# A recommendation tower with one-hot picks: slabs of 512 samples, one-hots by chunk from ids in PSUM, and a single operand buffer

**Profile.** One profiled execution on the slowest core, in us unless ns is written; L12 is line 12 of the kernel. 1 busy time (PEld: TensorE's weight loads), 2 busy tenths in 40 slices (PEclk: granted clock), 3 DMA queues, 4 the chain that ended last, 5 costly groups with the idle time before them and its releaser, 6 DMA issues.

```text
span 440.0 us, 13589 instructions
## 1 busy us (share of the span) xinstructions
PE 364.3 (83%) x6156; PEld 324.5 (74%) x6156; DVE 232.7 (53%) x203; ACT 170.2 (39%) x283; POOL 319.2 (73%) x276
## 2 busy tenths in 40 slices
PE   1778679779889997979899797997899699987747
PEld 1767669768869897768788697886878489776636
DVE  4779939662739373662738365392838238431010
ACT  2334426251623552251523434262533316343422
POOL 5888878877878777787878787787878778776000
PEclk9998999998998998998989898999999889999997
DMA  6967432242423323232422313332333323222000
GB/s 153 323 209 230 101 81 78 64 98 52 87 74 72 74 60 94 61 91 52 83 69 74 77 49 91 77 78 64 75 83 69 78 57 87 51 50 51 0 3 2
DMA packets 25758, 36.53 MB, mean 83 GB/s; under 512 B 8651, under 2 KB 19668, under 8 KB 25701
## 3 DMA queue, kind: packets, MB, share of 16 engines
q0 software_dynamic: 8704, 17.84, 16.3%
q1 hardware_dynamic: 16708, 17.71, 16.0%
q10 hardware_dynamic: 288, 0.11, 0.1%
HBM read 35.63 MB, written 0.01 MB: 81 GB/s over the span
## 4 chain that ended last, share of the span: by engine, by line
POOL 55%; PE 21%; issue 17%; DMA 3%; ACT 2%; DVE 1%; DVEq 0%; ACTq 0%
POOL rows L182 55%; PE layer L530 5%; PE dots L491 4%; PE pick L475 4%; PE pick L476 3%; DMA rows<-in_tbl,index 3%; PE pick L530 2%; PE turned L455 2%; PE zturn L502 1%; DMA index<-in_ids 0%; ACT h L315 0%; ACT h L317 0%; ACT packed L300 0%; DVE onehot L414 0%; ACT eT L289 0%
## 5 line engine op out<-in xcount | busy, mean ns | idle before, releaser
L182 POOL DMA_INDIRECT rows<-in_tbl,index x272 | 319.0, 1173 | 85.0 <-issue 81.7
L414 DVE TENSOR_TENSOR onehot<-ids_of,row_of 128x1024 fp32r<-128x1024 int32 (+1 forms) x160 | 196.1, 1270 | 108.7 <-PE pick L476 103.1
L475 PE MATMUL pick<-onehot,hi 128*128 128x256 f32 x672 | 185.8, 310 | 26.0 <-DVE lo L423 11.3
L476 PE MATMUL pick<-onehot,lo 128*128 128x256 f32 x672 | 177.3, 297 | 2.4 <-issue 2.4
L475 PEld LDWEIGHTS pick<-onehot,hi 128*128 128x128 f32 x672 | 138.8, 206 | 30.7 <-DVE lo L423 11.6
L476 PEld LDWEIGHTS pick<-onehot,lo 128*128 128x128 f32 x672 | 139.1, 207 | 4.1 <-issue 4.1
L280 ACT COPY pickedT<-pick 128x256 f32<-128x256 f32 x80 | 29.9, 373 | 168.9 <-PE pick L476 168.8
L491 PE MATMUL dots<-eT 128*27 128x27 f32 x4096 | 55.1, 197 | 13.5 <-issue 9.8
L455 PE MATMUL turned<-ident,rows 128*128 128x128 f32 x272 | 45.9, 287 | 22.2 <-DMA rows<-in_tbl,index 22.0
L491 PEld LDWEIGHTS dots<-eT 128*27 128x27 f32 x4096 | 45.7, 108 | 24.5 <-issue 21.5
L431 DVE STREAM_TRANSPOSE pairs<-dots 128x864 f32<-128x864 f32 x16 | 17.3, 1083 | 82.8 <-PE dots L491 82.8
(11 more groups left out here) (26 smaller groups left out, 83.7 us busy)
## 6 DMA issues: line engine op xcount, KB each, us to landing
ids_of<-in_picked_ids SPq DMA_DIRECT2D x80, 128.0 KB
rows<-in_tbl,index POOLq DMA_INDIRECT x272, 3.4
pickedT<-in_picked SPq DMA_DIRECT2D x4, 512.0 KB, 6.4
eT<-in_picked SPq DMA_DIRECT2D x4, 512.0 KB, 6.4
pickedT<-in_picked SPq DMA_DIRECT2D x2, 640.0 KB, 4.0
w1s<-in_w SPq DMA_DIRECT2D x1, 768.0 KB
w2s<-in_w SPq DMA_DIRECT2D x1, 512.0 KB
index<-in_ids SPq DMA_DIRECT2D x1, 202.5 KB, 6.4
```

The source lines that it names most:

```text
L182: pool.indirect_dma_start(rows[:, n % 2, a, :], None, tables[f], bass.IndirectOffsetOnAxis(ap=index[:, n, f:f + 1].bitcast(U32), axis=0),) ...
L414: nc.vector.tensor_tensor(onehot[:, i % RING, 0:n, :], ids_of[:, at % ID_SLOTS, :].unsqueeze(1).to_broadcast([128, n, UNIT]), row_of[:, ch ...
L475: nc.tensor.matmul(bank[:, 0:UNIT], hi[:, part], onehot[:, i % RING, c, :], start=first, stop=False)
L476: op = nc.tensor.matmul(bank[:, 0:UNIT], lo[:, part], onehot[:, i % RING, c, :], start=False, stop=last)
```

**Timings so far.**

- time, median of 3: 442.51 us
- the profiled execution: its own time, its span: 441.79 us, 440.0 us
- mean granted clock of TensorE, as a share of full speed: 0.953
- busy: TensorE matmul: 364.3 us (83%)
- busy: VectorE: 232.7 us (53%)
- busy: ScalarE: 170.2 us (39%)
- busy: GpSimd (issue of the gathers): 319.2 us (73%)
- chain that ended last, by engine: GpSimd 55%, TensorE 21%, issue 17%, DMA 3%

**Task.**

```python
# 2048 samples, 27 features, embeddings of 128 floats, 16 dense inputs; all float32
e = stack([tbl_f[ids[:, f]] for f in range(27)], axis=1)      # [2048, 27, 128]
dot = einsum('bnd,bmd->bnm', e, e)                            # all pairs of each sample
z = the 351 entries of dot with i < j                         # [2048, 351]
h = concatenate([z, dense_ctx], axis=1)                       # [2048, 367]
h = maximum(h @ W_top1 + b_top1, 0)                           # [2048, 512]
h = maximum(h @ W_top2 + b_top2, 0)                           # [2048, 256]
y = h @ W_top3                                                # [2048, 1]
# tables: 10 have 1000 or 1250 rows and are "picked"; 17 (the others) are "gathered"
```

**Modification.**

- Picks are made for 512 samples (a slab) rather than 256 (a unit); a matmul of a pick has 512 columns and fills a whole PSUM bank. There is one pick bank rather than two.
- ScalarE copies the ids of a feature from SBUF into one of two PSUM banks and in doing so turns them into floats; VectorE compares that bank with one row number per partition, chunk by chunk, 512 elements at a time, with a one-input instruction. Before, it compared ids and row numbers, both in SBUF, with a two-input instruction over 1024 or 1280 elements.
- `eT` is single. The dots of tile n stand right behind the last bank of tile n, and no longer between the turns of tile n+1.
- The whole first slab (all ten features) is picked before the dots of tile 0; tile 0 is turned after the seventh feature. Picks end with tile 11 rather than tile 14. The pair turns use the bank of the layers.

```diff
-BUNCHES = 2
-BUNCH = max(CHUNKS) // BUNCHES
-PER_TILE = NP * BUNCHES // UNIT_TILES
-EARLY = NP // 2 * BUNCHES
-BEFORE_DOTS = 4
+
+BUNCH = 2
+SLAB_BUNCHES = ALL // BUNCH
+PICKS = {0: (0, 0, 0, 0, 0, 4), 1: (3, 3, 3, 2, 2, 0), 2: (3, 3, 3, 2, 2, 0), 3: (3, 3, 2, 2, 2, 0)}
+for tile in range(SLAB_TILES, TILES - SLAB_TILES):
+    PICKS[tile] = (3 if tile % 2 else 2, 2, 2, 2, 2, 0)
+for tile in range(TILES - SLAB_TILES, TILES):
+    PICKS[tile] = (0, 0, 0, 0, 0, 0)
 RING = 3
-ID_SLOTS = 4
+ID_SLOTS = 2
 RAW = 4
+TURN_EARLY = 6
 
...
+        ids_of = sb("ids_of", [128, ID_SLOTS, SLAB], I32)
         rows = sb("rows", [128, 2, NG, DIM])
         hi = sb("hi", [128, ALL * DIM], F32R)
         lo = sb("lo", [128, ALL * DIM], F32R)
-        onehot = sb("onehot", [128, RING, BUNCH, UNIT], F32R)
-        pickedT = sb("pickedT", [128, 2, NP, UNIT])
-        eT = sb("eT", [128, 2, TILE, FEATURES])
+        onehot = sb("onehot", [128, RING, BUNCH, SLAB], F32R)
+        pickedT = sb("pickedT", [128, 2, NP, SLAB])
...
         turned = [pb(f"turned{k}") for k in range(2)]
         dots = pb("dots", 2)
-        pick = [pb(f"pick{k}") for k in range(2)]
+        idb = [pb(f"idb{k}") for k in range(2)]
+        pick = pb("pick")
         layer = pb("layer")
-        zturn = pb("zturn")
 
...
 
-            u, k, part = i // (NP * BUNCHES), i // BUNCHES % NP, i % BUNCHES
-            n = CHUNKS[k] // BUNCHES
-            return u, k, range(FIRST[k] + part * n, FIRST[k] + (part + 1) * n)
-
-        def trip_of_unit(u):
...
+            def copy_ids(i):
+                if i < SLABS * NP:
+                    act.wait_ge(ids_loaded[i % ID_SLOTS], 16 * (i // ID_SLOTS + 1))
+                    if i >= 2:
+                        act.wait_ge(onehot_ready, bunches_to(i - 1))
+                    nc.scalar.copy(idb[i % 2][:, :], ids_of[:, i % ID_SLOTS, :]).then_inc(ids_copied, 1)
+
             picks_seen = [0]
 
             def copy_picks(count):
                 for i in range(picks_seen[0], picks_seen[0] + count):
-                    u, k, _ = bunch(i)
-                    if i % BUNCHES == BUNCHES - 1:
-                        if u >= 2 and k == 0:
-                            act.wait_ge(picked_placed, UNIT_TILES * (u - 1))
+                    s, k, chunks = bunch(i)
+                    if chunks.stop == FIRST[k] + CHUNKS[k]:
+                        copy_ids(s * NP + k + 2)
+                        if s >= 2 and k == 0:
+                            act.wait_ge(picked_placed, SLAB_TILES * (s - 1))
                         act.wait_ge(onehot_used, i + 1)
-                        nc.scalar.copy(pickedT[:, u % 2, k, :], pick[(u * NP + k) % 2][:, 0:UNIT])\
-                          .then_inc(pick_copied, 1)
...
 
             def place_picked(n):
-                u, t = n // UNIT_TILES, n % UNIT_TILES
-                if n >= 2:
-                    act.wait_ge(dots_filled, 2 * (n - 1))
-                act.wait_ge(pick_copied, NP * (u + 1))
-                nc.scalar.copy(eT[:, n % 2, :, NG:FEATURES],
-                               pickedT[:, u % 2, :, t * TILE:(t + 1) * TILE].rearrange("p f b -> p b f"))\
+                s, t = n // SLAB_TILES, n % SLAB_TILES
+                if n >= 1:
+                    act.wait_ge(dots_filled, 2 * n)
+                act.wait_ge(pick_copied, NP * (s + 1))
+                nc.scalar.copy(eT[:, :, NG:FEATURES],
+                               pickedT[:, s % 2, :, t * TILE:(t + 1) * TILE].rearrange("p f b -> p b f"))\
                   .then_inc(picked_placed, 1)
 
...
+            act.wait_ge(weights_loaded, 16 * (PARTS + 4))
+            place_picked(0)
+            copy_picks(PICKS[0][5])
+            for n in range(1, TILES - 1):
                 u = n // 2 - 1
                 copy_turned(n, 0)
-                copy_picks(2)
-                if n % 2 == 1 and u >= 0:
-                    copy_layer(u, 1)
-                elif u >= 1:
-                    copy_layer(u - 1, 5)
...
-                at = u * NP + k
-                if i % BUNCHES == 0:
-                    dve.wait_ge(ids_loaded[at % ID_SLOTS], 16 * (at // ID_SLOTS + 1))
+                s, k, chunks = bunch(i)
+                at = s * NP + k
+                if chunks.start == FIRST[k]:
+                    dve.wait_ge(ids_copied, at + 1)
                 if i >= RING:
                     dve.wait_ge(onehot_used, i - RING + 1)
-                nc.vector.tensor_tensor(
-                    onehot[:, i % RING, 0:n, :],
-                    ids_of[:, at % ID_SLOTS, :].unsqueeze(1).to_broadcast([128, n, UNIT]),
-                    row_of[:, chunks.start:chunks.stop].unsqueeze(2).to_broadcast([128, n, UNIT]),
-                    ALU.is_equal).then_inc(onehot_ready, 1)
-
+                for c, chunk in enumerate(chunks):
+                    op = nc.vector.tensor_scalar(onehot[:, i % RING, c, :], idb[at % 2][:, :],
+                                                 row_of[:, chunk:chunk + 1], None, ALU.is_equal)
+                op.then_inc(onehot_ready, 1)
             def split_low(k):
                 dve.wait_ge(hi_split, k + 1)
                 part = chunks_of(k)
...
                 nc.vector.transpose(pairs[:, FEATURES:WRAPPED, :].rearrange("p j (h q) -> p j h q", h=2),
                                     by_pair[:, 0:SHIFTS, :, :]).then_inc(dots_regrouped, 1)
 
+            at = 0
             for k in range(NP):
-                for part in range(BUNCHES):
-                    one_hots(k * BUNCHES + part)
-                split_low(k)
-
-            at = NP * BUNCHES
+                for part in range(CHUNKS[k] // BUNCH):
+                    one_hots(at)
+                    at += 1
+                    if part == 0:
+                        split_low(k)
+            used = SLAB_BUNCHES
             for n in range(TILES):
-                upto = min(EARLY + PER_TILE * (n + 1) + BEFORE_DOTS + RING - 1, BUNCHES_IN_ALL)
-                while at < upto:
+
+                used += sum(PICKS[n][0:5])
+                while at < min(used + RING - 1, BUNCHES_IN_ALL):
                     one_hots(at)
                     at += 1
                 regroup(n)
+                used += PICKS[n][5]
 
         @block.tensor
...
-                        pe.wait_ge(pick_copied, at - 1)
-                    if u == 0 and i % BUNCHES == 0:
-                        pe.wait_ge(lo_split, k + 1)
+                    s, k, chunks = bunch(i)
+                    if chunks.start == FIRST[k]:
+                        if s > 0 or k > 0:
+                            pe.wait_ge(pick_copied, s * NP + k)
+                        if s == 0:
+                            pe.wait_ge(lo_split, k + 1)
                     pe.wait_ge(onehot_ready, i + 1)
                     for c, chunk in enumerate(chunks):
                         part = slice(chunk * DIM, (chunk + 1) * DIM)
                         first = chunk == FIRST[k]
                         last = chunk == FIRST[k] + CHUNKS[k] - 1
-                        nc.tensor.matmul(bank[:, 0:UNIT], hi[:, part], onehot[:, i % RING, c, :], start=first, stop=False)
-                        op = nc.tensor.matmul(bank[:, 0:UNIT], lo[:, part], onehot[:, i % RING, c, :], start=False, stop=last)
+                        nc.tensor.matmul(pick[:, :], hi[:, part], onehot[:, i % RING, c, :], start=first, stop=False)
+                        op = nc.tensor.matmul(pick[:, :], lo[:, part], onehot[:, i % RING, c, :], start=False, stop=last)
                     op.then_inc(onehot_used, 1)
...
                     pe.wait_ge(zT_copied, n)
+                if results_before(n) > 0:
+                    pe.wait_ge(layer_copied, results_before(n))
                 for part in range(PARTS):
                     src = packed[:, part * ANCHORS:(part + 1) * ANCHORS, :].rearrange("p i k -> p (i k)")
-                    op = nc.tensor.transpose(zturn[0:PAIRS, part * TILE:(part + 1) * TILE], src, ident[:, :])
+                    op = nc.tensor.transpose(layer[0:PAIRS, part * TILE:(part + 1) * TILE], src, ident[:, :])
                 op.then_inc(zturn_filled, 1)
...
             pe.wait_ge(ident_loaded, 16)
-            for n in range(TILES - 1):
+            for k in range(NP):
+                picks(CHUNKS[k] // BUNCH)
+                if k == TURN_EARLY:
+                    for j in range(NB):
+                        turn_rows(0, j)
+            pe.wait_ge(weights_loaded, 16 * (PARTS + 4))
+            dot_products(0, 0)
+            dot_products(0, 1)
+            picks(PICKS[0][5])
+            for n in range(1, TILES - 1):
                 u = n // 2 - 1
                 turn_rows(n, 0)
-                picks(2)
-                if n % 2 == 1 and u >= 0:
-                    dense_layer(u, 1)
-                elif u >= 1:
-                    dense_layer(u - 1, 5)
+                picks(PICKS[n][0])
+                if n % 2 and u >= 0:
+                    dense_layer(u, 3)
                 turn_rows(n, 1)
```

(165 more changed lines are left out.)

69 lines of the change are left out of this document (15 added, 54 removed).

**Predicted.** The prediction took GpSimd's gathers, one behind another, to bound the kernel. Its terms, 442 - 67 (gathers) + 18 (start) + 25 (middle tiles) - 10 (tail), gave 408 us, rounded to 406, range 382 to 430.

**Effect.** The edit cost 7.3% of the run time.

The changed kernel takes 476.05 us (median of 4 runs, 473.5 to 480.85) against 442.0 us (median of 4, 441.48 to 445.3): a ratio of 1.0734, 95% interval 1.0649 to 1.0819. It is slower by 7%, where a time of 406 us was predicted.

The account below looks back on a forecast made before the run.

Parts of the forecast that it names:

- the gathers get faster: On GpSimd: with compares reading PSUM with one full-size input, nearly every gather takes 0.94 + 0.30 us.
- the 67 us: GpSimd's gathers, on the path: 272 x 1.24 = 337 us, 67 us less than 404.
- the start: First slab, ahead of the first dots: GpSimd waits for the turns of tiles 0 and 1, an estimated 18 us.
- the tiles in the middle: Eleven tiles: new TensorE waits (pick bank, one eT, placement) of 2 to 4 us each, some 25 us beyond the gathers' pace.
- the tail: End of the kernel, after the last gather: about 10 us shorter, as picks have ended.
- The rival named in the prediction: Gathers stay slowed by compares from PSUM, 1.8 us half the time, plus the startup stall: about 450 us; slower 0.10.
- The sum's waits: The waits added in the forecast: 18 us for GpSimd at the start, some 25 us over eleven middle tiles.
- the largest term: The saving on GpSimd's gathers, 67 us, entered in the sum as lying on the path.

Follow-up runs that it names:

- its control: The kernel before with one bank for the turns and pair turns in the bank of the layers, its own compares from SBUF kept: 446.56 us, ratio 1.009.

**Why the prediction was wrong.**

**The cause of the slowdown.** TensorE, not GpSimd, paces the changed kernel, and the loss is time in which TensorE stands idle: it is busy for 365.1 us in a span of 472.9 us, and was busy for 364.3 us in 440.0, so idle time grew by 32.1 us. The main part lies in the eleven tiles behind the first, which take 26.3 us each instead of 24.2: a feature's first matmul now waits for ScalarE to empty the one pick bank, 28.2 us in these tiles, and unexplained gaps at the dots came on top (17.8 us, where all such gaps were 6.3 before); the 18.5 us of waiting for gathered rows went away. With the second pick bank back, and a bank of the turns given up for it, the kernel took 450.19 us, against 474.86 us for the change and 442.0 us before, and a tile took 23.5 us. Another 5.5 us of idle time lie ahead of the first tile's dots and 8.0 us in the last four tiles, where TensorE waits 12.5 us for ScalarE's packing ahead of the pair turns (1.4 us before); no run tested this last wait. The granted clock is no rival for the eleven tiles (0.96 in both kernels); in the last four it was 0.86 against 0.96, and what that cost is open.

**Right: the gathers get faster.** The forecast was 0.94 us a gather once the compares read PSUM with one full-size input, against 1.17 us on average. Measured: 954 ns, and 0.94 us in the midst of a row of 14 compares. The Trainium skill, in "GPSIMD Engine Reference", section "1. Specifications", says that GpSimd shares its SBUF interfaces with VectorE and lists VectorE instructions with two SBUF inputs as a source of contention. The traces agree: 1173 ns beside compares with two SBUF inputs, 954 ns without them. The change took away the second input and moved the first to PSUM at once, and no run tells which of the two did it.

**Wrong: that this saves 67 us on the path.** This is the step that failed: the 67 us, 272 gathers at 1.24 instead of 1.49 us each, were subtracted in full. The prediction read "one gather behind another" as "the gathers bound the kernel", and booked all that they save. But a chain that never waits can stand beside another that hardly does. The trace before had the bound in it: TensorE waited for gathered rows for 22.0 us in all, so no more than about that could be won before TensorE took over, whatever the gathers cost. With the compares alone moved to PSUM in the kernel before, the gathers ended at 366 us instead of 404, and the time was 439.26 us: 7.3 us less than its control of 446.56.

**Right in size, and booked on the wrong path: the start.** The forecast was that GpSimd waits some 18 us for the turns of the first two tiles, as all ten features of 512 samples are compared ahead of the first dots. It waited 9.0 and 13.9 us there, 22.9 in all. A compare was put at 0.6 us and took 0.67 in a row of eight (5.35 us). But GpSimd's wait is not what the end depends on. The first tile's dots end 20.6 us later (85.65 against 65.02 us), and 15.1 us of this is TensorE's own work brought forward, which it has less of at the end. With only half of the first slab picked the dots ended at 65.17 us and the kernel took 454.88 us, 20.0 us less; but that kernel leaves out 17.3 us of TensorE's work there and does not put it anywhere else.

**Wrong: the tiles in the middle.** The prediction gave TensorE 20 us of work a tile and 2 to 4 us of new waits, against 21 us of gathers. TensorE was busy for 241.4 us of the 289.5 in which eleven tiles ran, which is 21.9 us a tile, and idle for 4.4 us a tile. The prediction named the right wait, the one pick bank (28.2 us over eleven tiles, 2.6 us a tile, inside the 2 to 4 us), and had nothing for the gaps at the dots (1.6 us a tile); but it added the waits to the gathers' pace of 21 us, and took 20 us for a busy time of 21.9 (21.5 before the change). That pace of 21 us was never reached. With the second pick bank back a tile took 23.5 us, less than the 24.2 us of before, so this one wait is worth more than the whole loss of the middle. The wider matmuls gave nothing that shows in the busy time (365.1 us in all, 364.3 before).

**Wrong: the tail.** The forecast was a tail some 10 us shorter, because picks end three tiles earlier. The last four tiles did become 11.0 us shorter, since TensorE has 19.0 us less to do in them and is idle for 8.0 us more. But from the last gather to the end it is 54 us, where it was 36 before (the prediction had 33), since TensorE came to these tiles 44 us late. The late end of TensorE's own work is what sets the end; the last gather begins at 417.6 us and is not what the end waits for.

**The other side.** The rival named in the prediction (450 us, if gathers stayed slow beside compares from PSUM) is not what happened: gathers were fast. The real way to the other side was one that the prediction did not price: TensorE was already nearly full, and the new waits came out of its own time. The sum's waits were of about the right size and the time still came out 46 us above the range of 382 to 430, because the largest term was not there to be had.

**What to carry to other kernels.**

An engine that issues without a gap is the bound only if the others wait for it: add up what the busiest other engine waits for it (here 22.0 us), and take that as the most that speeding it up can give. When an engine is busy for 220.5 of 250 us, as TensorE was before the change, every new wait on it has little slack to hide in, so count the new waits against that engine's own time. When work moves from the end to the start, compare busy and idle time between the same marks, and not the marks alone: the first tile was 20.6 us late here, and only 5.5 us of it was idle time. A run that leaves work out gives an upper bound, not a price. A buffer given up for the sake of another engine is better taken where its copy is hidden: one bank less for the turned rows and a shared bank for the pair turns cost 4.6 us together in the kernel before, and one bank less for the picks cost 24.7 us in the changed one.

**What the runs showed of the hardware.**

- A gather beside a run of two-input compares was not just slower but in step with them. In the trace before, timelines of GpSimd and VectorE:

```profile
...
24.09 1.97 POOL L182 DMA_INDIRECT rows<-in_tbl,index  x1 [0.30 <-issue]
26.36 1.97 POOL L182 DMA_INDIRECT rows<-in_tbl,index  x1 [0.30 <-issue]
28.64 1.97 POOL L182 DMA_INDIRECT rows<-in_tbl,index  x1 [0.30 <-issue]
...
```

```profile
...
24.02 1.22 DVE L414 TENSOR_TENSOR onehot<-ids_of,row_of 128x1024 fp32r<-128x1024 int32 x1
26.29 1.23 DVE L414 TENSOR_TENSOR onehot<-ids_of,row_of 128x1024 fp32r<-128x1024 int32 x1 [1.05 <-PE pick L476]
27.43 1.22 DVE L423 TENSOR_TENSOR lo<-pickedT,hi 128x1024 fp32r<-128x1024 f32 x1
28.57 1.22 DVE L414 TENSOR_TENSOR onehot<-ids_of,row_of 128x1024 fp32r<-128x1024 int32 x1
...
```

  Gathers start every 2.27 us, each 0.07 us behind the start of a two-input instruction (24.02, 26.29, 28.57); within a run such instructions start every 1.14 us. The gather at 24.09 took 1.97 us although VectorE was idle for the 1.05 us ahead of 26.29. That a gather has to wait for the end of such an instruction is a reading, not shown.
- A one-input compare of 512 elements out of PSUM takes 741 ns, and 8 in a row 5.35 us; the two-input compare of 1024 elements out of SBUF takes 1.22 us and started every 1.14 us. For the same elements VectorE is slower with one-input compares chunk by chunk out of PSUM (227.2 us of compares against 196.1), and at 256 elements much more so (475 ns each, 267.6 us in all).
- With 128 small matmuls in a row (256 records) TensorE had 26.4 us of unexplained gaps over 16 tiles, 15 of them and the longest 2.6 us; with two rows of 64 in eleven of the tiles, 9.5 us. They are not bound to small matmuls: the kernel before had 15 such gaps, 20.8 us, of which 11.0 us stood at its picks.
